# One operand of four DVE computations moved from SBUF to PSUM in a graph kernel on one core

## What was changed

Four operands that DVE reads are moved to PSUM, and what shared that part of PSUM is laid out anew.

- **Digits.** The numbers 0 to 15 are copied once into `ps_digit` in PSUM, and the two comparisons read them there.
- **Running counts.** `ones` is a bank of PSUM instead of 512 columns of SBUF.
- **Rounds.** AR1's own rows get a copy in PSUM, `kept`, which a copy of 1664 elements renews after each round. A new function `iterate_kept` takes the place of `iterate` for AR1 in rounds 1 to 9: all three subtractions read `kept`; the positive part of the first layer goes from PSUM into `rec` in SBUF instead of staying in `u_first`, so the maximum over the layers now has both operands in SBUF. `u_first` shrinks from 96 to 76 columns of 32. Round 0 and the other classes keep `iterate`.
- **Node numbers.** `number` has 512 elements instead of 1536, is written by POOL's iota as before, and is copied once into a bank of PSUM, `ps_number`. `which` is made by three instructions of 512 elements, one for each row of the window, instead of one of 1536. The bank is taken from `ps_sum`, which has three banks instead of four, and PE waits for the superblock three back instead of four back.

```diff
-        ones = early.take([SIDE])
-        number = last.take([RUN * WINDOW, P])
+        number = last.take([NODES])
+        ones = ps_all[:, 7 * SIDE:8 * SIDE]
+        ps_digit = ps_all[:, 6 * SIDE + 208:6 * SIDE + 224]
-        u_first = ps_all[:, 0:6 * SIDE].rearrange("p (a b) -> p a b", b=C)
+        KEPT = CAPS[AR1][0]
+        U_COLS = 8 * SIDE // C - KEPT
+        u_first = ps_all[:, 0:U_COLS * C].rearrange("p (a b) -> p a b", b=C)
+        kept = ps_all[:, U_COLS * C:8 * SIDE].rearrange("p (a b) -> p a b", b=C)
-        ps_sum = [ps_all[:, k * SIDE:(k + 1) * SIDE] for k in (4, 5, 6, 7)]
+        ps_sum = [ps_all[:, k * SIDE:(k + 1) * SIDE] for k in (4, 5, 6)]
+        ps_number = ps_all[:, 7 * SIDE:7 * SIDE + NODES]
...
-            nc.gpsimd.iota(number, [[P, RUN], [0, WINDOW], [1, P]], base=0, channel_multiplier=0,
+            nc.gpsimd.iota(number, [[1, NODES]], base=0, channel_multiplier=0,
...
-                h = n % 4
-                if n >= 4:
-                    pe.wait_ge(s_added, n - 3)
+                h = n % 3
+                if n >= 3:
+                    pe.wait_ge(s_added, n - 2)
...
+            step(V.tensor_copy(ps_digit, small[:, 32:48]))
...
                 done.inc(V.tensor_tensor(digit_is[k], digits[:, k].unsqueeze(2).to_broadcast([P, NC_, 16]),
-                                         small[:, 32:48].unsqueeze(1).to_broadcast([P, NC_, 16]), ALU.is_equal))
+                                         ps_digit.unsqueeze(1).to_broadcast([P, NC_, 16]), ALU.is_equal))
...
+            def iterate_kept():
+                (c0, n0, _), *more = layers_of(AR1, 0, KEPT)
+                first, rows = recorded(c0, n0, 0), rows_of_class(AR1)
+                done.inc(V.tensor_tensor(u_first[:, 0:n0, :], first, kept, ALU.subtract))
+                for col, n, at in more:
+                    done.inc(V.tensor_tensor(u_more[:, at - n0:at - n0 + n, :], recorded(col, n, at), kept[:, 0:n, :],
+                                             ALU.subtract))
+                v.wait_ge(s_dve, done.value())
+                done.inc(V.scalar_tensor_tensor(first, u_first[:, 0:n0, :], 0.0, weights_of(c0, n0), ALU.max, ALU.mult))
...
+                for col, n, at in more:
+                    step(V.tensor_tensor(first[:, 0:n, :], first[:, 0:n, :], u_more[:, at - n0:at - n0 + n, :], ALU.max))
+                step(V.tensor_tensor(rows, kept, first, ALU.add))
...
+            step(V.tensor_copy(kept, rows_of_class(AR1)))
             for it in range(1, ITERATIONS):
...
-                iterate_class(AR1)
+                iterate_kept()
                 if it < HIST:
                     v.sem_inc(s_ahead, 1)
+                    step(V.tensor_copy(kept, rows_of_class(AR1)))
                 background(it)
...
             v.wait_ge(s_numbers, 1)
+            step(V.tensor_copy(ps_number, number))
...
-                done.inc(V.scalar_tensor_tensor(which[n % 2], rows[:, :, C:C + 1].to_broadcast([P, RUN * WINDOW, P]),
-                                                -float(n * RUN * P), number, ALU.add, ALU.is_equal))
+                by_window = which[n % 2].rearrange("p (b k) j -> p k b j", b=RUN)
+                for k in range(WINDOW):
+                    done.inc(V.scalar_tensor_tensor(by_window[:, k], windows[h][:, :, k, C:C + 1].to_broadcast([P, RUN, P]),
+                                                    -float(n * RUN * P), ps_number.rearrange("p (b j) -> p b j", b=RUN),
+                                                    ALU.add, ALU.is_equal))
```

More of the change, by code:

```diff
@@ L376, in resnorm_gnn @@
         ps_small = ps_all[:, 3072:3584]
-        u_first = ps_all[:, 0:6 * SIDE].rearrange("p (a b) -> p a b", b=C)
+        KEPT = CAPS[AR1][0]
+        U_COLS = 8 * SIDE // C - KEPT
+        u_first = ps_all[:, 0:U_COLS * C].rearrange("p (a b) -> p a b", b=C)
+        kept = ps_all[:, U_COLS * C:8 * SIDE].rearrange("p (a b) -> p a b", b=C)
+        assert CAPS[BR][0] <= U_COLS
         ps_msg = [ps_all[:, k * SIDE:(k + 1) * SIDE] for k in (0, 1)]
         ps_z = [ps_all[:, k * SIDE:(k + 1) * SIDE] for k in (2, 3)]
-        ps_sum = [ps_all[:, k * SIDE:(k + 1) * SIDE] for k in (4, 5, 6, 7)]
+        ps_sum = [ps_all[:, k * SIDE:(k + 1) * SIDE] for k in (4, 5, 6)]
+        ps_number = ps_all[:, 7 * SIDE:7 * SIDE + NODES]
         s_clear = sem("input_tiles_cleared")
@@ L1814, in begin @@
                     step(V.tensor_tensor(y, y, self.sum.unsqueeze(2).to_broadcast([P, n, C]), ALU.subtract))
-                    mid = min(n, 96)
-                    for a, b in ((0, mid), (mid, n)):
-                        if a < b:
-                            step(V.tensor_tensor(u_first[:, 0:b - a, :], y[:, a:b], y[:, a:b], ALU.mult))
-                            step(V.tensor_reduce(self.var[:, a:b], u_first[:, 0:b - a, :], AX.X, ALU.add))
+                    for a in range(0, n, U_COLS):
+                        b = min(n, a + U_COLS)
+                        step(V.tensor_tensor(u_first[:, 0:b - a, :], y[:, a:b], y[:, a:b], ALU.mult))
+                        step(V.tensor_reduce(self.var[:, a:b], u_first[:, 0:b - a, :], AX.X, ALU.add))
                     step(V.memset(self.deg, 1.0))
@@ L1899, in _ @@
             half_bu = [(0, 44), (44, CAPS[BU][0])]
+            assert CAPS[BU][0] - 44 <= U_COLS
             def unread_constant(part_):
@@ L1920, in background @@
                     finish(BU)
+            def iterate_kept():
[8 more added lines that the diff above has]
+                for col, n, at in more:
+                    rises = u_more[:, at - n0:at - n0 + n, :]
+                    done.inc(V.scalar_tensor_tensor(rises, rises, 0.0, weights_of(col, n), ALU.max, ALU.mult))
+                v.wait_ge(s_dve, done.value())
+                for col, n, at in more:
+                    step(V.tensor_tensor(first[:, 0:n, :], first[:, 0:n, :], u_more[:, at - n0:at - n0 + n, :], ALU.max))
+                step(V.tensor_tensor(rows, kept, first, ALU.add))
             assert NB // 2 == 24
+            step(V.tensor_copy(kept, rows_of_class(AR1)))
             for it in range(1, ITERATIONS):
@@ L2022, in add_sums @@
                 v.wait_ge(s_x1[h], x1_of(h, n + 1))
-                step(V.tensor_tensor(u["y"], ps_sum[h].rearrange("p (r f) -> p r f", f=C), u["x"][:, :, 0:C], ALU.add))
+                step(V.tensor_tensor(u["y"], ps_sum[n % 3].rearrange("p (r f) -> p r f", f=C), u["x"][:, :, 0:C], ALU.add))
                 v.sem_inc(s_added, 1)
```

## The computation

```python
# layer 0, ten rounds; f starts as x
up = maximum(f[dst] - f[src], 0) * sqrt(edge_weight)[:, None]
f  = f + maximum(segment_max(up, src), 0)
x  = layernorm(x + f)
# layer 1
feat_src = x * outdeg**-0.5
agg = segment_sum(feat_src[src] + edge_attr, dst)
x   = layernorm(x + (agg @ weight) * indeg**-0.5 + bias)
```

## Baseline

| | |
|---|---|
| median of 3 runs | 3813.15 us (3811.17 to 3815.01) |
| the profiled execution: its time, its span | 3820.78 us, 3819.0 us |
| POOL busy | 2876.0 us, 75% of the span |
| DVE busy | 2200.8 us, 58% |
| PE busy | 358.7 us, 9% |
| ACT busy | 109.0 us, 3% |
| TensorE clock granted, mean | 0.949 of full speed |
| data moved | 235.01 MB, 62 GB/s on average |

### Profiler output for the unedited kernel

How to read it: one execution, slowest core, us unless ns; L and a number is a source line. 1 busy time by engine, 2 the same in 40 slices (tenths; PEclk the granted TensorE clock), 3 DMA queues, 4 the chain that set the end, 5 groups by cost and what they waited for, 6 DMA issues and landing times.

```text
span 3819.0 us, 15632 instructions
## 1 busy us (share of the span) xinstructions
PE 358.7 (9%) x2106; PEld 322.4 (8%) x2106; DVE 2200.8 (58%) x3971; ACT 109.0 (3%) x209; POOL 2876.0 (75%) x2687
## 2 busy tenths in 40 slices
PE   1100000000100000000000000000000000444445
PEld 1000000000000000000000000000000000444445
DVE  9888889979701043356556984007531250576778
ACT  0000000000000000000000000010100000000111
POOL 7777777776767777777777887777777777777771
PEclk9999999999999999999999999999999998676676
DMA  1222121129122156334332111022111102455453
GB/s 29 31 38 28 26 33 22 22 47 39 23 33 46 26 130 122 61 100 116 100 112 89 28 32 34 11 34 68 34 38 44 41 26 64 106 137 137 119 132 103
DMA packets 446100, 235.01 MB, mean 62 GB/s; under 512 B 332104, under 2 KB 403967, under 8 KB 444840
## 3 DMA queue, kind: packets, MB, share of 16 engines
q1 hardware_dynamic: 268094, 95.48, 12.6%
q0 software_dynamic: 87328, 74.02, 11.3%
q10 hardware_dynamic: 90570, 64.49, 7.2%
HBM read 126.98 MB, written 110.93 MB: 62 GB/s over the span
## 4 chain that ended last, share of the span: by engine, by line
POOL 50%; issue 16%; DVE 3%; POOLq 1%; DMA 1%; PE 0%; SPq 0%; DVEq 0%
POOL arena L867 18%; POOL arena L857 10%; POOL arena L929 10%; POOL x_d L880 9%; POOL arena L875 3%; DVE arena L2009 1%; DVE arena L2006 1%; POOLq L867 0%; DMA tab_d<-arena 0%; PE ps_all L1132 0%; POOLq L857 0%; POOLq L929 0%; DMA rec_d<-arena 0%; POOLq L880 0%; DMA arena<-tab_d,arena 0%
## 5 line engine op out<-in xcount | busy, mean ns | idle before, releaser
L798 POOL DMA_INDIRECT arena<-in_x_dram,arena x784 | 819.6, 1045 | 261.9 <-issue 255.7
L867 POOL DMA_INDIRECT arena<-tab_d,arena x639 | 691.1, 1081 | 194.9 <-issue 194.9
L857 POOL DMA_INDIRECT arena<-rec_d,e_idx x429 | 471.5, 1099 | 151.6 <-issue 134.4
L1761 DVE TENSOR_TENSOR ps_all<-arena 128x640 f32<-128x640 f32 (+6 forms) x110 | 126.1, 1147 | 757.4 <-DMA arena<-tab_d,arena 376.5
L929 POOL DMA_INDIRECT arena<-x_d,arena x392 | 443.1, 1130 | 124.4 <-issue 124.4
L880 POOL DMA_INDIRECT x_d<-arena x323 | 329.3, 1020 | 98.5 <-issue 98.5
L1132 PE MATMUL ps_all<-arena 128*128 128x128 f32 x1176 | 235.0, 388 | 159.9 <-DVEq L2013 159.9
L1110 PE MATMUL ps_all<-ident,arena 128*128 128x128 f32 x98 | 24.0, 418 | 2320.6 <-DVEq L1979 2320.6
L1132 PEld LDWEIGHTS ps_all<-arena 128*128 128x128 f32 x1176 | 225.2, 297 | 171.2 <-issue 156.8
L1110 PEld LDWEIGHTS ps_all<-ident,arena 128*128 128x128 f32 x98 | 18.3, 216 | 2324.5 <-issue 2170.5
L875 POOL DMA_INDIRECT arena<-hist_d,arena x108 | 118.1, 1094 | 32.9 <-issue 32.9
(11 more groups left out here) (252 smaller groups left out, 1481.5 us busy)
## 6 DMA issues: line engine op xcount, KB each, us to landing
x_d<-arena ACTq DMA_DIRECT2D x48, 520.0 KB, 2.8
arena<-x_d SPq DMA_DIRECT2D x48, 520.0 KB, 4.0
arena<-in_x_dram,arena POOLq DMA_INDIRECT x784
rec_d<-arena ACTq DMA_DIRECT2D x14, 896.0 KB, 10.3
arena<-in_x_dram ACTq DMA_DIRECT2D x48, 256.0 KB, 2.9
out_dram<-arena ACTq DMA_DIRECT2D x48, 256.0 KB, 2.8
arena<-tab_d,arena POOLq DMA_INDIRECT x639, 2.4
tab_d<-arena SPq DMA_DIRECT2D x9, 1120.0 KB, 4.7
```

The lines of the kernel that those rows point to most:

```text
L798: nc.gpsimd.indirect_dma_start(hidden[h][:, c, a * C:(a + 1) * C], None, x, bass.IndirectOffsetOnAxis(ap=gx[:, a, g * GC + c:g * GC + c + ...
L857: nc.gpsimd.indirect_dma_start(rec[:, c, :], None, rec_d, bass.IndirectOffsetOnAxis(ap=e_idx[:, c:c + 1], axis=0), bounds_check=ROWS - 1, ...
L867: nc.gpsimd.indirect_dma_start(rec[:, c, 0:C], None, tab_d[it], read_index(c), bounds_check=P * HC - 1, oob_is_err=False).then_inc(s_round ...
L1761: done.inc(V.tensor_tensor(rise(n, at), ends_of(col, n, at), base, ALU.subtract))
```

## A guess before measuring

POOL's gather issues bound the kernel, lengthened by DVE instructions with two SBUF operands. Terms -11.1 - 11.0 - 11.0 - 0.9 - 27 + 1.7 sum to -59 us: median 3813.15 to 3754 us, range 3738 to 3776.

## Timing with the edit

The edit saved 1.3% of the run time.

The changed kernel takes 3763.49 us, the median of 4 runs (3759.16 to 3770.0), against 3814.08 us for the kernel before in the same series: 0.9867 of it, with an interval of 0.9856 to 0.9879. That is 50.6 us less. 3754 was forecast, and the time lies in the forecast's range. Run once more, in another series, it stood at 0.9859 (0.9843 to 0.9876). The first execution that was profiled has a span of 3768.2 us and is the longest of the four.

What follows compares the result with a forecast made beforehand.

Steps and rivals of the forecast that it cites:

- The mechanism: DVE instructions with two SBUF operands hold a POOL gather that begins under them; one PSUM operand, whichever it is, prevents that.
- Digits and running counts: First stage: two issues under the comparisons fall to about 0.94 us, -11.1 us; issues under the scans freed, -11.0 us.
- the 22 us: Gain from digits and running counts, expected to reach the end of the first stage's gathers, last issue near 1061.
- The slack of DVE: DVE idle before the records: 53 us in the profile, 31 us left with POOL 22 us earlier.
- the stall: POOL's 9.90 us pause ahead of 941.33; rival that it grows and the 22 us are waited for: 3776, chance 0.05.
- Rounds: AR1's nine rounds: issues under the 1664-wide subtraction freed, -12.3 us, less 1.4 given back, net -11.0 us.
- the maxima: AR1's rounds: now read SBUF twice and catch gathers by chance, giving back 0.15 us per round, 1.4 in all.
- the rival of the copy: AR1's rounds: the copy renewing `kept` holds POOL, up to 1.41 us in each of 8, +11, 3765; chance 0.08.
- Iota: Ahead of layer 1's first gather: a third of the elements, 1.49 us falls to 0.5 to 1.5, -0.9 us taken.
- Layer 1: Gathers freed from the node-number comparison, some caught again by other two-SBUF instructions: between -18 and -33, -27 us taken.
- The end: After 3701.37 DVE's own time counts: three pieces cost 0.14 us more in each of 12 superblocks, +1.7 us.

Runs made afterwards that it cites:

- psum_and_pieces: Changed kernel plus x blocks' layer-norm mean, reciprocal deviation and bias in PSUM, and other long two-SBUF-operand instructions cut into 384-element pieces: 3681.76 us, 0.9639 of the kernel before.

## Review

### Why the prediction was right, and where its sizes were off

- **The mechanism** is shown part by part: each operand put back brought its long issues back, and the four parts cost 9.5, 10.4, 13.9 and 25 us by their stages, 59 in all against 55 of the four together; the rounds' 13.9, from one execution, is the least sure. The whole traces agree with the few places shown. Take the issues that begin under a DVE instruction with two inputs, more than 0.3 us ahead of its end, and call one held that is more than 0.05 us above its undisturbed length: with an input in PSUM, none of 158 is held in the kernel before and 4 of 262 with the change, by 0.11 us at most; with both in SBUF, 408 of 492 and 374 of 431. The Trainium skill's page "SBUF — State Buffer", section "Who interferes with whom", says that two SBUF inputs contend with a POOL instruction that reads SBUF; the issues of 6.66 and 0.95 us under the same comparison agree. What it reports of a probe, that tensor_tensor did not stall such transfers, isn't borne out by these gathers, which read their row numbers from SBUF.
- **Digits and running counts**, -22.1 forecast at the end of the first stage: -19.2 (mean of two executions each). The step that was mis-sized is that the 22 us reach the end whole. They were freed (no long issue, 32 in the loop), but POOL, ahead by that much, meets what stays at other moments: by summing the issues' excess, the sort's instructions took some 41 us of POOL before and some 43 after. The issues that begin under them are as many as before (444 and 447, then 443 and 444); the sort's first masked copy alone rose from 10 us to 12. The slack of DVE that I counted on held (32.5 and 30.7 us of idle time left, 31 forecast), and the stall didn't grow.
- **Rounds**, -11.0 forecast: -9.0 in the rounds' stage (mean of six) and -1.2 behind it, so -10.2. The subtraction holds nothing any more, the maxima took 1.4 to 1.9 in all by summing (1.4 forecast), the copy 0.2, so the rival of the copy falls. The Trainium skill's page "VectorE: DVE Perf Modes", section "Why PSUM operands drop a tier", says that an operand in PSUM keeps an instruction out of the mode that uses both SBUF read ports; the copy's 1.90 us, where L1786 within SBUF took 1.03, and the issue of 1.00 us under it agree.
- **Iota**, -0.9: -0.8.
- **Layer 1**, -27: -24.8. The three pieces hold nothing. What the 365 gathers lose in the stretch fell from 45.1 and 42.1 us to 16.1 and 15.2, some 28 less, about what was forecast. The mis-sized step is what came back: POOL pauses longer between a few gathers, 128.5 and 127.0 us of "issue" in all instead of 124.4 and 124.5, its longest pause 3.5 and 3.3 instead of 2.1. There are three of those pauses in layer 1, 112 gathers apart, and POOL goes on 0.7 to 2.0 us after the last transfer on its queue has ended; so I read them as waits for landings, which the profile doesn't name. I had not counted that faster issues wait longer there.
- **The end**, +1.7: +0.2. The pieces cost their 1.5 us (36 take 22.56, had 21.06), but DVE's waits there, for PE above all, became about as much shorter.

The stages sum to -55 us (-19.2 - 9.0 - 1.2 - 0.8 - 24.8 + 0.2); the two series' medians fell by 50.6 and 54; 59 was forecast. Between forecast and stages lie 3 us of the first stage, 2 of layer 1 and 1 of the rounds, less 1.5 that the end didn't cost. What is left between stages and medians is no more than the draw of the execution, which moves by up to 10 us in the same code (spans of 3768.2 and 3758.3). The kernel psum_and_pieces shows that the change took less than half of what was to be had: 138 us (3820.24 in its series less 3681.76).

### What to carry to other kernels

Where POOL issues indirect gathers one after another and bounds the kernel, look in the timeline for issues longer than the usual one, and at the DVE instruction whose end lies just ahead of theirs; an operand in PSUM frees them, even one of 16 numbers, and so does cutting the instruction into pieces of some 0.5 us. Cost both by the place and not by the instruction: a freed gather meets the next instruction with two SBUF operands, most of all in a tight loop of them. And take a stage's time from several executions when its holds are met by chance; one execution alone suggested that nearly half of the rounds' gain was missing.

### What the runs showed of the hardware that was not expected

A held issue is let go when the instruction ends under which it began, even where the next one follows at once and also reads SBUF twice: under 28 comparisons in a row each issue but the first took 1.30 us, where two whole ones had made it 6.66. And an issue that begins together with the instruction isn't held: of the issues counted above that met two SBUF inputs in the kernel before, 81 of the 85 that began in the instruction's first 0.05 us went through, and 404 of the 407 that began later were held. So an issue of usual length that began that early says nothing about the operands. A copy of 256 to 512 elements that writes PSUM took 501 ns on average where the same one within SBUF took 370, while instructions with two inputs and one operand in PSUM cost nothing more (0.69 us for 512 elements, 13.28 for 6272 twice, as before).
